# New values of the second application made inside its first two blocks, and unread matmuls in three waits of TensorE

## The edit

The new values are no longer made ahead of the second application. Only those of chunk 0 and the first pair of heads are; the other fifteen portions (a chunk by a pair of heads, four matmuls each) are put behind single steps of blocks 0 and 1. DVE applies the batch norm in place in `hT`, a portion at a time, and copies the products from PSUM into `values`; ACT copies none. PE and DVE run blocks 0 and 1 unrolled. The mask products of the first three score tiles of the second application stand ahead of the encoder block on DVE, and the load of ring slot 3 stands ahead of that of slot 1. `stay_busy` issues matmuls of 128 x 512 that nobody reads: three ahead of the wait for the last scaled sums, one behind the encoder block, three behind the decoder block; ahead of the last two PE waits for the block's last chunk, and the product `hopw_mean` comes behind the second.

```diff
+MADE = {(0, j, 0): [(0, j + 1)] for j in range(ITERS - 1)}
+MADE.update({(1, j, 0): [(1, j + 1)] for j in range(1, ITERS - 1)})
+MADE.update({(0, 6, 1): [(1, 0)], (0, 7, 0): [(1, 1)]})
+KEPT = {(b, j, 2): made for (b, j, t), made in MADE.items() if t == 0}
+KEPT[0, 7, 0] = [(1, 0)]
+APPLIED = {(0, j, 3): [(0, j + 2)] for j in range(ITERS - 2)}
+APPLIED[0, 4, 3] = [(0, 6), (1, 0)]
+APPLIED[0, 5, 3] = [(0, 7), (1, 1)]
+APPLIED.update({(0, 6, 3): [(1, 2)], (0, 7, 3): [(1, 3)]})
+APPLIED.update({(1, j, 3): [(1, j + 4)] for j in range(4)})
...
+        set_up = NT - CT + 1
+
+        def emb_bank(q, ch):
+
+            at = (2 + ch % 2) * BANK
+            return (psA if q and ch > 1 else psB)[:, at:at + BANK]
...
-                for t in (1, 3):
+                for t in (3, 1) if b == 0 and isinstance(j, int) and j == 0 else (1, 3):
...
-                    if b == 0 and t == 1 and isinstance(j, int):
+                    if b == 0 and t == 1 and j == 0:
...
-            def emb_products(ch):
-
-                c = ch % 2
-                pe.wait_ge(emb_ready[ch % 4], ch // 4 + 1)
-                pe.wait_ge(chunk["emb"]["act"][c], ch // 2 + START)
+            def emb_products(q, ch):
+
+                done = q * CHUNKS + ch
+                pe.wait_ge(emb_ready[q], ch + 1)
+                if done >= 2:
+                    pe.wait_ge(values_ready, set_up + done - 1)
+                if done > CHUNKS + 1:
+                    pe.wait_ge(evacuated, BLOCKS + 1)
                 for t in range(CT):
-                    for q in range(PAIRS):
-                        at = t * F + q * P
-                        mm = pe.matmul(chunk_ps[c][:, at:at + P], emb_in[:, ch % 4, q, t * P:(t + 1) * P], wT_sb[:, q, :],
-                                       start=True, stop=True)
-                mm.then_inc(chunk["emb"]["mm"][c], 1)
+                    mm = pe.matmul(emb_bank(q, ch)[:, t * P:(t + 1) * P], hT[:, q, (ch * CT + t) * P:(ch * CT + t + 1) * P],
+                                   wT_sb[:, q, :], start=True, stop=True)
+                mm.then_inc(values_mm, 1)
...
                         pe.wait_ge(hopw_centered, 1)
+                        pe.wait_ge(values_ready, set_up + CHUNKS + 2)
+                    if a and b == PAIRS:
+                        pe.wait_ge(values_ready, set_up + PAIRS * CHUNKS)
...
+                    if a == 1 and b < PAIRS:
+                        for j in range(ITERS):
+                            for t in range(STEPS):
+                                end = t == STEPS - 1
+                                step(use + j, t, 1, acc, j == 0 and t == 0, j == ITERS - 1 and end)
+                                for q, ch in MADE.get((b, j, t), ()):
+                                    emb_products(q, ch)
...
 
+            def stay_busy(times):
+
+                for _ in range(times):
+                    pe.matmul(psB[:, 0:BANK], mean_of[:], values[:, 0:2].rearrange("p t f -> p (t f)"),
+                              start=True, stop=True)
+
             application(0)
             pe.wait_ge(weights_in, 3 * 16)
+            pe.wait_ge(scaled, BLOCKS)
+            stay_busy(3)
 
             pe.wait_ge(scaled, BLOCKS + 1)
             for o in range(PAIRS):
@@ -757,13 +795,14 @@
             mlp("enc", encw)
             pe.wait_ge(dec_bias_set, 2)
             pe.wait_ge(hopw_in, 16)
+            pe.wait_ge(chunk["enc"]["h"][1], CHUNKS // 2 + START)
+            stay_busy(1)
             for half in range(2):
                 at = slice(half * 2 * F, (half + 1) * 2 * F)
                 for q in range(PAIRS):
                     mm = pe.matmul(psB[:, at], mean_of[:], hopw[:, q, at], start=q == 0, stop=q == PAIRS - 1)
             mm.then_inc(hopw_mean, 1)
-            for ch in range(CHUNKS):
-                emb_products(ch)
+            emb_products(0, 0)
             application(1)
 
             pe.wait_ge(evacuated, 2 * BLOCKS - 1)
@@ -794,6 +833,8 @@
 
             pe.wait_ge(ident_set, 1)
             pe.wait_ge(hopw_ready, 1)
+            pe.wait_ge(chunk["enc"]["h"][1], CHUNKS + START)
+            stay_busy(3)
             turn(0)
...
-            with act.Fori(0, CHUNKS // 2) as i:
-                for c in range(2):
-                    copy_values(i, c, chunk["emb"]["mm"], chunk["emb"]["act"])
...
+            dve.wait_ge(mask2_in[0], 16)
+            mask_scores(1, APP, 0, mask8[:, 0])
+            dve.wait_ge(mask2_in[1], 16)
+            mask_scores(1, APP, 2, mask8[:, 1], (0,))
             mlp("enc")
             dve.wait_ge(stats_done, BLOCKS * QUARTERS + CHUNKS)
             bn_coefficients(PARAMS.index("enc_mlp_g"), PARAMS.index("enc_mlp_beta"))
-            def apply_emb(ch):
-                if ch >= 4:
-                    dve.wait_ge(chunk["emb"]["mm"][ch % 2], (ch - 4) // 2 + 1 + START)
-                apply_bn(emb_in[:, ch % 4], ch, emb_ready[ch % 4])
-
-            for ch in range(4):
-                apply_emb(ch)
-            dve.wait_ge(mask2_in[0], 16)
-            for hh in range(2):
-                mask_scores(1, APP, 0, mask8[:, 0], (hh,))
-                apply_emb(4 + 2 * hh)
-                apply_emb(5 + 2 * hh)
-            dve.wait_ge(mask2_in[1], 16)
-            mask_scores(1, APP, 2, mask8[:, 1])
-
-            for c in range(2):
-                dve.wait_ge(chunk["emb"]["act"][c], CHUNKS // 2 + START)
-
+
+            def apply_emb(q, ch):
+
+                here = hT[:, q, ch * CHUNK:(ch + 1) * CHUNK]
+                dve.tensor_scalar(here, here, norm[:, 2, q:q + 1], norm[:, 3, q:q + 1], ALU.mult, ALU.add
+                                  ).then_inc(emb_ready[q], 1)
+
+            def keep_emb(q, ch):
+
+                dve.wait_ge(values_mm, set_up + q * CHUNKS + ch + 1)
+                dve.tensor_copy(values[:, ch * CT:(ch + 1) * CT, q * P:(q + 1) * P],
+                                emb_bank(q, ch).rearrange("p (t f) -> p t f", t=CT)).then_inc(values_ready, 1)
+
+            def emb_behind(b, j, t):
+
+                if b == 0 and j == 0 and t == 0:
+                    mask_scores(1, APP, 2, mask8[:, 1], (1,))
+                for q, ch in KEPT.get((b, j, t), ()):
+                    keep_emb(q, ch)
+                for q, ch in APPLIED.get((b, j, t), ()):
+                    apply_emb(q, ch)
+
+            apply_emb(0, 0)
+            apply_emb(0, 1)
+            keep_emb(0, 0)
...
                 use = APP + b * ITERS + j
+                if b < PAIRS:
+                    dve.wait_ge(values_ready, set_up + b * CHUNKS + j + 1)
...
+                if b < PAIRS:
+                    for j in range(ITERS):
+                        for t in range(STEPS):
+                            second(b, j, t)
+                            if b and j == 0 and t == 0:
+                                scale_second(b - 1)
+                            emb_behind(b, j, t)
+                        if b and j == 0:
+                            elu(b - 1)
+                        if b == 0 and j == 4:
+                            center_weights()
+                    continue
                 for t in range(STEPS):
                     second(b, 0, t)
-                    if b and t == 0:
+                    if t == 0:
                         scale_second(b - 1)
-                if b:
-                    elu(b - 1)
-                else:
-                    center_weights()
+                elu(b - 1)
```

More of the change, by code:

```diff
@@ L151, in gnn_kernel @@
     x_half = mid("x_half", [P, QUARTERS - 1, CHUNK])
-    emb_in = placer(region + 4 * (PAIRS * N + NT * F + 2 * SPAN))("emb_in", [P, 4, PAIRS, CHUNK])
     ring_at = region + 4 * (PAIRS * N + NT * F + 2 * PAIRS * SPAN)
@@ L243, in gnn_kernel @@
         chunk = {}
-        for tag, names in (("enc", ("cin", "mm", "exp", "act", "mixed", "h")), ("emb", ("mm", "act"))):
+        for tag, names in (("enc", ("cin", "mm", "exp", "act", "mixed", "h")),):
             chunk[tag] = {n: slots(f"{tag}_{n}") for n in names}
-        emb_ready = slots("emb_ready", 4)
+        emb_ready = slots("emb_ready", PAIRS)
         stats_done = sem("stats_done")
@@ L861, in _ @@
         def _(act):
[L863 to L866, removed]
             act.wait_ge(consts_set, 1)
```

## The program it belongs to

```python
Xw = einsum('hnd,hde->hne', X.reshape(n, H, D).transpose(1, 0, 2), W)
sig = sigmoid(f1[:, :, None] + f2[:, None, :])          # f1, f2: Xw times the two halves of V
att = masked_softmax(sig, adj)                          # both patterns are adj
Xa = einsum('hij,hjd->hid', att, Xw)                    # first application
emb = mlp_block(batchnorm(Xa), enc_W, ...)              # elu(x W + b) + x, then a batchnorm
Y = einsum('hij,hjd->hid', att, heads(emb))             # second application
Y = einsum('hnd,hed->hne', Y, W)
out = mlp_block(elu(Y), dec_W, ...)
# x = layernorm(x + out); then three hops p = adj @ p, out = x w0 + sum p w_k, and a layernorm
```

## Baseline

| | us |
|---|---|
| median of 3 runs | 2337.45 |
| lowest and highest | 2330.47, 2339.76 |
| profiled execution, its own time | 2335.38 |
| its span in the trace | 2333.6 |
| PE busy | 2077.7 (89%) |
| ACT busy | 2011.9 (86%) |
| DVE busy | 1540.0 (66%) |
| mean granted TensorE clock | 0.971 |

### Its profile

The page is one execution under the profiler, slowest core; times in us unless marked ns, Lnnn a source line. Parts: engine busy times, 40 slices in busy tenths (PEclk is TensorE's granted clock), DMA queues, the critical chain, the costliest instruction groups (busy, mean ns, idle before and its releaser), DMA issues.

```text
span 2333.6 us, 26347 instructions
## 1 busy us (share of the span) xinstructions
PE 2077.7 (89%) x9836; PEld 1030.0 (44%) x9836; DVE 1540.0 (66%) x1529; ACT 2011.9 (86%) x1103; POOL 101.0 (4%) x130
## 2 busy tenths in 40 slices
PE   6999887777878887789999999979999999999998
PEld 2333222222222222253333333334488888888886
DVE  6988866677778987786676767671245554544556
ACT  7999999999999999859999999944477767777777
POOL 0000010000000000000011110001100000000001
PEclk8999999999999999999999999989999999999999
DMA  7999899887768676628898988813355655464556
GB/s 261 356 344 333 265 208 223 202 271 252 266 261 315 254 267 261 253 88 321 329 356 328 352 330 310 333 50 127 122 176 144 185 158 146 146 205 140 145 172 192
DMA packets 211813, 551.25 MB, mean 236 GB/s; under 512 B 15728, under 2 KB 114416, under 8 KB 188816
## 3 DMA queue, kind: packets, MB, share of 16 engines
q1 hardware_dynamic: 181824, 494.01, 60.3%
q0 software_dynamic: 24192, 37.76, 8.2%
q10 hardware_dynamic: 5712, 18.35, 2.1%
HBM read 390.60 MB, written 193.00 MB: 250 GB/s over the span
## 4 chain that ended last, share of the span: by engine, by line
PE 42%; ACT 25%; issue 14%; DVE 11%; DMA 6%; SPq 1%; ACTq 0%; POOL 0%; DVEq 0%; POOLq 0%
PE psA L835 26%; ACT ring L905 12%; DVE ring L1158 8%; ACT ring L882 7%; ACT ring L914 5%; PE psA L654 5%; PE psB L791 5%; PE psB L663 2%; DMA quarter_in<-adj_scratch 2%; DMA scores_scratch<-ring 2%; PE psB L654 1%; PE psB L818 1%; PE psA L576 1%; DMA ring<-scores_scratch 1%; SPq L406 1%
## 5 line engine op out<-in xcount | busy, mean ns | idle before, releaser
L1158 DVE TENSOR_TENSOR ring<-ring,mask 128x2048 f32<-128x2048 f32 x384 | 862.3, 2286 | 302.0 <-ACT ring L914 148.8
L654 PE MATMUL psA<-ring,lhs 128*64 128x512 f32 x3072 | 725.6, 619 | 194.0 <-DVE ring L1158 176.0
L905 ACT ACTIVATE ring<-f_rows,f_half 128x2048 f32<-128x2048 f32 x382 | 743.1, 1989 | 19.2 <-DMA scores_scratch<-ring 8.6
L835 PE MATMUL psA<-adjr,right 128*128 128x512 f32 x2688 | 616.1, 390 | 1.8 <-issue 1.5
L1053 ACT ACTIVATE adjr<-adj 128x2048 fp32r<-128x2048 uint8 x252 | 465.7, 1911 | 152.6 <-PE psA L835 149.8
L835 PEld LDWEIGHTS psA<-adjr,right 128*128 128x128 f32 x2688 | 502.7, 188 | 106.4 <-issue 2.3
L654 PEld LDWEIGHTS psA<-ring,lhs 128*64 128x64 f32 x3072 | 237.9, 141 | 660.3 <-issue 594.6
L882 ACT ACTIVATE ring<-ring 128x4096 f32<-128x4096 f32 x128 | 461.1, 3602 | 0.0
L663 PE MATMUL psB<-ring,ones 128*32 128x512 f32 x2048 | 246.0, 598 | 0.0
L654 PE MATMUL psB<-ring,lhs 128*64 128x512 f32 x1024 | 228.0, 598 | 13.3 <-DVE ring L1158 10.4
L914 ACT ACTIVATE ring<-ring 128x2048 f32<-128x2048 f32 x128 | 236.5, 1896 | 0.0
(11 more groups left out here) (141 smaller groups left out, 1010.2 us busy)
## 6 DMA issues: line engine op xcount, KB each, us to landing
scores_scratch<-ring SPq DMA_DIRECT2D x64, 2048.0 KB, 8.4
ring<-scores_scratch SPq DMA_DIRECT2D x64, 2048.0 KB, 9.2
adj<-sums_scratch SPq DMA_DIRECT2D x240, 256.0 KB, 2.7
mask<-in_adjT SPq DMA_DIRECT2D x32, 1024.0 KB, 8.4
mask<-adj_scratch SPq DMA_DIRECT2D x96, 256.0 KB, 3.5
adj<-adj_scratch SPq DMA_DIRECT2D x96, 256.0 KB, 2.7
sums_scratch<-sums SPq DMA_DIRECT2D x80, 256.0 KB, 3.6
quarter_in<-adj_scratch SPq DMA_DIRECT2D x64, 256.0 KB, 4.9
```

What stands on the lines that cost most here:

```text
L654: mm = pe.matmul(acc[D * hh:D * hh + D, at], lhs[:, t, hh * D:(hh + 1) * D], ring[:, t, hh, at], start=first, stop=last, tile_position=(0, ...
L835: mm = pe.matmul(acc, w[:, g * STEPS + t, k], adjr[:, g, t], start=g + t + k == 0, stop=g == GROUPS - 1 and t == STEPS - 1 and k == 1)
L905: act.activation(ring[:, t, hh], f1, ACT.Tanh, bias=f2_half[:, ds(j * STEPS + t, 1), 2 * q + hh], scale=0.5).then_inc(tanh_done[t], 1)
L1158: dve.tensor_tensor(ring[:, t, hh], ring[:, t, hh], m, ALU.mult).then_inc(masked[t], 1)
```

## Measured

Change in run time: -0.41%.

The changed kernel takes 2327.24 us (median of 11 runs, 2321.44 to 2328.88); the kernel before, run beside it, takes 2336.4 us (11 runs). The ratio is 0.9959, 95% interval 0.9948 to 0.997: 9.6 us faster by the ratio (0.0041 x 2336.4), 9.2 us by the medians, a little under half a per cent.

A forecast was written before the change was run, and what follows sets the result against it. It took TensorE to become the bound of blocks 0 and 1, where ACT had paced the rounds. Sum: 2337.45 - 14.5 (gap) - 1.5 - 1 (spared low clock) + 7.5 (blocks), near 2328 us; range 2318 to 2336 in 8 cases of 10.

The forecast's parts named there:

- The gap: Between the last batch norm coefficients and the second application's first step: one portion of sixteen stays, 14.5 us gained.
- The portions (four matmuls each) inside the blocks: Blocks 0 and 1: fifteen portions of about 1.05 us cost PE 15.7 us; 7.5 us come back.
- The forecast's two parts: Blocks 0 and 1: 242 us fully packed, 4 us more; with idle time at block changes and hand-overs, 7.5 us.
- The claim that TensorE becomes the bound of these blocks: Blocks 0 and 1, paced by ACT before: portions cost PE 15.7 us against 11.6 us idle, so TensorE bounds them.
- The unread matmuls: They spare low clock: 1.5 us at first turn and products after the decoder, 1 us ahead of the encoder.
- The strongest way to the other side: Blocks 0 and 1: switches drain TensorE's pipeline and stall DVE; portions cost 2 us or more, time about 2345 us.

## Afterwards

### Why the prediction was right

The forecast was 2328 us, the time is 2327.24. That they meet within 1 us is partly luck: runs of the changed kernel go from 2321.44 to 2328.88 us, and inside the sum some terms came out by errors that cancel, as told below. The main cause is overlap. The new values stood alone between the two applications; with one portion of sixteen left there, the way from the last batch norm coefficients to the first step of the second application fell from 19.57 to 5.46 us, a gain of 14.1 us. The other fifteen portions lengthened blocks 0 and 1 from 237.92 to 245.31 us, a return of 7.4 us. The unread matmuls, which nobody reads and which only keep TensorE busy in waits, go with about 3 us less in the traced stages of the encoder and of the first rows; without them the change still gains 5.8 us.

The gap, forecast 14.5 us: measured 14.1. The forecast had the moved product (the mean of the hop weights, now behind the encoder block) end 2 to 3 us after the coefficients; it ended 3.5 us after them. The unread matmul ahead of it and its own first half ran at the granted clock of 0.50: 1.8 us for the one, forecast 0.9, and 5.01 us for a product that took 3.60 at full clock.

The portions (four matmuls each) inside the blocks, forecast at 1.05 us each and 7.5 us of return: 1.09 us and 7.4 us. The price was right by luck. It came from the 128 records of the stage before, 16.78 us, part of which ran at a low clock (mean 0.85 in that gap); in the kernel before with the unread matmuls alone the same records took 14.45 us at a clock of 1.00, 0.90 us for eight. Between steps a portion costs 0.20 us on top of its matmuls, which the forecast left out: portions of one, four and eight matmuls took 0.42, 1.09 and 1.98 us. The return is less than 15 x 1.09 = 16.4 us because PE, which had waited 11.66 us in these two blocks, waits 5.00 us now (6.7 us), and because the steps themselves got shorter (2.3 us): a group of 64 records took 14.31 us before and 13.96 us now. The forecast's two parts were off and cancelled: 242 us of packed work and 3.5 us of idle time, measured 240.31 and 5.00. With one matmul in place of four in each portion, and DVE's part unchanged, the blocks took 240.39 us; with the portions multiplied twice, 256.07. So it is mainly TensorE's time that is paid for; of the 7.4 us, 2.5 stayed with a quarter of the matmuls, and how much of these belongs to DVE's copies or the unrolled code is open.

The claim that TensorE becomes the bound of these blocks is right for the rounds where it has no wait, 14.97 us against the 14.78 us at which ACT paced them; ACT's own idle time in the two blocks rose from 3.98 to 9.75 us (237.92 - 233.94, 245.31 - 235.56). It is too strong for the whole: 5 us of waits remain, 3.5 of them around the change of blocks and the centring of the hop weights, and with the portions doubled 1.75 us more work fitted into waits.

The unread matmuls, forecast 1 us ahead of the encoder block and 1.5 us behind the decoder: the encoder stage went from 42.09 to 40.94 us, the first rows from 9.71 to 7.79. The first holds in every trace with them (40.94 to 41.26 us against 42.09 and 42.42 without). The second does not, and that it came in the changed kernel's trace is luck as far as is known: of four traced kernels with the unread matmuls two show 7.8 us and two 9.5. Without them the change gave 5.8 of its 9.6 us by the ratios (by the medians they add 1.6 us); alone in the kernel before they gave nothing that could be measured (ratio 1.0004, interval 0.9995 to 1.0013), though its trace has 0.8 us off the encoder stage and 0.2 off the rows. That they are worth the 2.5 us of the forecast in every execution is not shown.

The strongest way to the other side, that each change between steps and portions stalls and a portion costs 2 us or more, did not come: a portion took 1.09 us, 0.20 of it beyond its matmuls, 3 us for fifteen.

The Trainium skill, "Perfetto Trace Analysis", section "Optimization Strategy", says that a kernel whose most-contended engine changes over time may gain when its regimes are interleaved. This case agrees: the interleaving took 14.1 us out of one stage and put 7.4 us into another.

### What to carry to other kernels

Work that stands alone between two long stages can go into the waits of the next one, but price it at the clock of that place, with a fixed cost for each piece (here 0.20 us), and by what the engine there has left: here 16.4 us of matmuls met 11.66 us of idle time, not all of it usable, and 7.4 us came back. A double and a quarter of the moved work, with all else the same, tell in two runs which engine pays. Unread matmuls need the same proof at each place: one held in every trace, one in half of them, and one only offset the delay that it caused.

### What the runs showed of the hardware

The granted clock behind a wait can be lost again after it was won. Behind the decoder block PE stood idle for 8.0 us in each kernel with unread matmuls. In the changed kernel these ran at 0.50 to their end (5.45 us) and ended 0.98 us ahead of the turn, the transposes that come next; the clock was 1.00 in the turn. In the kernel before with the unread matmuls alone they sped up midway (0.50, then a mean of 0.71 over the stretch in which it rose) and ended 1.98 us ahead of the turn; the clock was 1.00 in that wait and a mean of 0.60 in the turn, and the first products took 8.11 us instead of 7.03. The two levels are those that the Trainium skill, "TensorE: Matmul & The Clock Gate", section "What's actually happening", tells of: the engine starts throttled and activity releases it. The trace agrees with that, 0.50 being 1.2 GHz and 1.00 being 2.4 GHz; what decides whether the release still holds at the turn was not isolated here.

The length of a group of records hides small waits: PE's group of 64 step records lasted 14.31 us, 14.17 of them busy, in rounds that wait for masked scores, and 13.96 us in rounds that do not, though the timeline lists no idle time inside either.

A few full matmuls put between column-tiled ones have a fixed price: one, four and eight float32 matmuls of 128 x 128 between steps of 128 x 64 tiles took 0.42, 1.09 and 1.98 us, 0.22 us for each matmul and 0.20 us for each piece. What the 0.20 us consist of was not isolated.
